# A recommender tower kernel: other order of loads and work in its first microseconds, and in its last layer

### What is the reference?

```python
e = jnp.stack([tbl_0[ids[:, 0]], ..., tbl_32[ids[:, 32]]], axis=1)      # 1024 x 33 x 128
row, col = np.triu_indices(33, k=1)                                      # 528 pairs
inner = e[:, row] * e[:, col]
fm = relu(einsum('bpd,ad->bpa', inner, attn_W) + attn_b)
scores = einsum('ba,bpa->bp', gnn, fm)
attn = softmax(scores, axis=1)
attn_output = einsum('bp,bpd->bd', attn, inner) * 100.0
h = concatenate([gnn, attn_output, gnn], axis=1)
h = maximum(h @ W_top1 + b_top1, 0.0)        # 384 -> 512
h = maximum(h @ W_top2 + b_top2, 0.0)        # 512 -> 256
y = h @ W_top3                               # 256 -> 1
```

### What was edited?

At the head: the table bases are loaded on ScalarE's queue; the gnn features are loaded only once the first four gathers have landed, and the tower's weights once block 1 has. TensorE runs 40 matmuls of the identity with itself ahead of its first transposes. Sets 0 and 1 are not split: both of their halves are plain fp32 matmuls (`WHOLE`). The product of set 0 is formed in two halves, and the sum of two parts of w1 moves to a later place on VectorE. At the tail: VectorE copies two of the last tile's four diagonal groups and GpSimd the other two; the last layer's outputs for the first 896 rows are computed in one job on four column groups, 224 rows on each, in place of two jobs of 448 columns; their stores are issued ahead of the last 128 rows' layers.

```diff
@@ sizes, tower jobs @@
+    WHOLE = 2
+    WARM_UP = 40
+    LANE = (BATCH - P) // GROUPS
...
-        TOWER_JOBS = (first[0] + second[0] + first[1] + second[1]
-                      + first[2] + third[0] + second[2] + third[1] + third[2])
+        lanes = [(slice(0, BATCH - P), 2, 0)]
+        TOWER_JOBS = (first[0] + second[0] + first[1] + second[1] + third[0] + lanes + third[1] + third[2])
...
+        def formed(s):
+            return s + 2
+        def split(s):
+            return s - WHOLE + 1
@@ sync @@
             sp.dma_start(ids_raw[:, :], ids_cols).then_inc(index_loaded, 16)
-            sp.dma_start(base[:, :], table_base).then_inc(index_loaded, 16)
             sp.dma_start(attn_w[:, :], attn_w_t).then_inc(consts_loaded, 16)
             sp.dma_start(attn_bias[:, :], attn_b).then_inc(consts_loaded, 16)
-            sp.dma_start(gnn[:, :], gnn_t).then_inc(consts_loaded, 16)
+            for v in range(BSETS):
+                sp.wait_ge(first_gathered[v], 16)
+            sp.dma_start(gnn[:, :], gnn_t).then_inc(gnn_loaded, 16)
+            block_landed(sp, 1)
             sp.dma_start(w1[:, :, :], w_top1.rearrange("(k p) n -> p k n", p=P)).then_inc(tower_loaded, 16)
...
+            flat = out.rearrange("b o -> o b")
+            sp.wait_ge(layer_copied, TOWER_JOBS.index(lanes[0]) + 1)
+            for g in range(GROUPS):
+                sp.dma_start(flat[:, LANE * g:LANE * (g + 1)], result[TSETS * g:TSETS * g + 1, :]).then_inc(stored, 16)
             sp.wait_ge(layer_copied, len(TOWER_JOBS))
-            sp.dma_start(out.rearrange("b o -> o b"), result[:, :]).then_inc(stored, 16)
+            sp.dma_start(flat[:, BATCH - P:BATCH], last_result[:, :]).then_inc(stored, 16)
@@ gpsimd @@
+            nc.gpsimd.memset(gnn_col[:, :, :, :, :], 0.0).then_inc(ident_zeroed, 1)
             pool.wait_ge(index_ready, 2)
...
-            nc.gpsimd.memset(gnn_col[:, :, :, :, :], 0.0).then_inc(ident_zeroed, 1)
             pool.wait_ge(ident_zeroed, 2)
-            pool.wait_ge(consts_loaded, 48)
+            pool.wait_ge(gnn_loaded, 16)
...
-            fill_diag(TILES - 1)
+            fill_diag(TILES - 1, range(2, GROUPS))
@@ vector @@
+                parts = 2 if s == 0 else 1
+                rows = GROUPS // parts
+                for part in range(parts):
...
+                    nc.vector.tensor_tensor(to.rearrange("p (g k i) -> p g k i", g=rows, k=SHIFTS),
+                                            left, right, ALU.mult).then_inc(product_ready, 1)
...
             product(1)
-            remainder(0)
             wrap_first(2)
             wrap_first(3)
-            dve.wait_ge(tower_loaded, 80)
-            nc.vector.tensor_tensor(w1[:, 0, :], w1[:, 0, :], w1[:, 2, :], ALU.add).then_inc(w1_summed, 1)
...
-                remainder(e + 1)
+                if e + 1 >= WHOLE:
+                    remainder(e + 1)
...
+                if e == 2 * BSETS:
+                    dve.wait_ge(tower_loaded, 80)
+                    nc.vector.tensor_tensor(w1[:, 0, :], w1[:, 0, :], w1[:, 2, :], ALU.add).then_inc(w1_summed, 1)
...
             softmax_turn(T)
+            dve.wait_ge(weights_turned, TILES)
+            dve.wait_ge(final_filled, TBLOCKS * T)
+            for g in range(2):
+                q = slice(TSETS * g, TSETS * (g + 1))
+                nc.vector.tensor_copy(diag[q, :, g, :], normed_t[q, :, :].rearrange("p i t -> p t i")).then_inc(
+                    last_diag_ready, 1)
@@ scalar @@
+            act.dma_start(base[:, :], table_base).then_inc(index_loaded, 16)
...
-            make_high(0)
...
-                make_high(e + 1)
+                if e + 1 >= WHOLE:
+                    make_high(e + 1)
@@ tensor @@
+                if s < WHOLE:
+                    pe.wait_ge(product_ready, formed(s))
+                    for c in range(3):
+                        last = nc.tensor.matmul(main_psum[:, at + c, 0:CHUNK], attn_w[:, :],
+                                                x[:, s % X_RING, HALF + CHUNK * c:HALF + CHUNK * (c + 1)],
+                                                start=True, stop=True)
+                    last.then_inc(main_done, 1)
+                    return
...
-                    pe.wait_ge(diag_ready, GROUPS * (T + 1))
+                    pe.wait_ge(diag_ready, GROUPS * (T + 1) - (2 if T == TILES - 1 else 0))
+                    if T == TILES - 1:
+                        pe.wait_ge(last_diag_ready, 2)
...
             pe.wait_ge(ident_made, 1)
+            for _ in range(WARM_UP):
+                nc.tensor.matmul(main_psum[:, 0, 0:P], ident[:, :], ident[:, :], start=True, stop=True)
             transpose_last(0, scores_psum[:, 1, 0:P])
...
+                bank = main_psum[:, job % TOWER_BANKS, :]
+                if layer == 2 and cols.stop - cols.start > P:
+                    for k in range(HIDDEN2 // P):
+                        for g in range(GROUPS):
+                            last = nc.tensor.matmul(bank[TSETS * g:TSETS * g + 1, 0:LANE], w3[:, k:k + 1],
+                                                    h2[:, k, LANE * g:LANE * (g + 1)], start=k == 0,
+                                                    stop=k == HIDDEN2 // P - 1)
+                    last.then_inc(layer_filled, 1)
+                    return
```

More of the change, by code:

```diff
@@ L83, in dlrm_tower_kernel @@
         total = sb("total", [P, 3])
-        result = sb("result", [1, BATCH])
+        result = sb("result", [P, LANE])
+        last_result = sb("last_result", [1, P])
         x_flat = x[:, :, :].rearrange("p s n -> p (s n)")
@@ L95, in dlrm_tower_kernel @@
         consts_loaded = sem("consts_loaded")
+        gnn_loaded = sem("gnn_loaded")
         tower_loaded = sem("tower_loaded")
@@ L131, in dlrm_tower_kernel @@
         diag_ready = sem("diag_ready")
+        last_diag_ready = sem("last_diag_ready")
         final_filled = sem("final_filled")
@@ L173, in dlrm_tower_kernel @@
         first, second, third = tower_jobs
-        TOWER_JOBS = (first[0] + second[0] + first[1] + second[1]
-                      + first[2] + third[0] + second[2] + third[1] + third[2])
+        lanes = [(slice(0, BATCH - P), 2, 0)]
+        TOWER_JOBS = (first[0] + second[0] + first[1] + second[1] + third[0] + lanes + third[1] + third[2])
         TOWER_EARLY = len(first[0] + second[0])
         TOWER_BETWEEN = TOWER_EARLY + len(first[1] + second[1])
-        TOWER_LAST = TOWER_JOBS.index(third[0][0])
+        TOWER_LAST = TOWER_BETWEEN
         TOWER_BANKS = 3
@@ L207, in _ @@
             sp.dma_start(b2[:, :], b_top2).then_inc(tower_loaded, 16)
+            flat = out.rearrange("b o -> o b")
+            sp.wait_ge(layer_copied, TOWER_JOBS.index(lanes[0]) + 1)
+            for g in range(GROUPS):
+                sp.dma_start(flat[:, LANE * g:LANE * (g + 1)], result[TSETS * g:TSETS * g + 1, :]).then_inc(stored, 16)
             sp.wait_ge(layer_copied, len(TOWER_JOBS))
-            sp.dma_start(out.rearrange("b o -> o b"), result[:, :]).then_inc(stored, 16)
-            sp.wait_ge(stored, 16)
+            sp.dma_start(flat[:, BATCH - P:BATCH], last_result[:, :]).then_inc(stored, 16)
+            sp.wait_ge(stored, 16 * (GROUPS + 1))
         @block.gpsimd
@@ L246, in set_columns, with fill_diag @@
                     "p (v g) -> p v g", g=GROUPS)).then_inc(gnn_ready, 1)
-            def fill_diag(T):
+            def fill_diag(T, groups=range(GROUPS)):
                 pool.wait_ge(weights_turned, T + 1)
@@ L257, in fill_diag @@
                     pool.wait_ge(last_gathered[t % 2], 16 * (t // 2 + 1))
-                for g in range(GROUPS):
+                for g in groups:
                     q = slice(TSETS * g, TSETS * (g + 1))
-                    wait(pool, diag_ready, GROUPS * T + g)
+                    wait(pool, diag_ready, GROUPS * T + g - groups[0])
                     nc.gpsimd.tensor_copy(diag[q, :, g, :], normed_t[q, :, :].rearrange("p i t -> p t i")).then_inc(
@@ L315, in product @@
                 if s >= X_RING:
-                    dve.wait_ge(main_done, 2 * (s - X_RING) + 1)
-                    dve.wait_ge(low_made, s - X_RING + 1)
+                    if s - X_RING < WHOLE:
+                        dve.wait_ge(main_done, 2 * (s - X_RING) + 2)
+                    else:
+                        dve.wait_ge(main_done, 2 * (s - X_RING) + 1)
+                        dve.wait_ge(low_made, split(s - X_RING))
                 row = FIELD_RING * BROWS * WRAPPED
                 start = ((n % FIELD_RING) * BROWS + GROUPS * v) * WRAPPED
[L321 to L324, removed]
+                parts = 2 if s == 0 else 1
+                rows = GROUPS // parts
+                for part in range(parts):
+                    at = start + part * rows * WRAPPED
+                    left = bass.AP(fields, at, [[row, P], [WRAPPED, rows], [0, SHIFTS], [1, FIELDS]])
+                    right = bass.AP(fields, at + 1, [[row, P], [WRAPPED, rows], [1, SHIFTS], [1, FIELDS]])
```

(42 more changed lines are left out.)

### Where does the old version spend its time?

The page is one execution under the profiler, slowest core; times in us unless marked ns, Lnnn a source line. Parts: engine busy times, 40 slices in busy tenths (PEclk is TensorE's granted clock), DMA queues, the critical chain, the costliest instruction groups (busy, mean ns, idle before and its releaser), DMA issues.

```text
span 1293.1 us, 21899 instructions
## 1 busy us (share of the span) xinstructions
PE 1246.0 (96%) x8820; PEld 878.7 (68%) x8820; DVE 1061.4 (82%) x725; ACT 904.2 (70%) x1007; POOL 655.6 (51%) x432
## 2 busy tenths in 40 slices
PE   4999999999999999999999999999999999999998
PEld 2666666777667776777667677677766777677765
DVE  5877788888988889888898889988898888988843
ACT  4777776777777777777767777677777777777752
POOL 7845448345475446744475533944546544651010
PEclk9999999999999999999999999999999999999999
DMA  3100000000000000000000000000000000000000
GB/s 92 28 18 15 15 13 18 13 15 17 9 20 18 14 13 11 22 13 17 17 11 18 15 13 15 15 15 15 17 10 17 17 13 13 10 21 6 1 1 1
DMA packets 10628, 20.76 MB, mean 16 GB/s; under 512 B 5025, under 2 KB 5793, under 8 KB 10530
## 3 DMA queue, kind: packets, MB, share of 16 engines
q0 software_dynamic: 8448, 17.32, 5.2%
q1 hardware_dynamic: 2082, 2.05, 0.5%
HBM read 19.34 MB, written 0.00 MB: 15 GB/s over the span
## 4 chain that ended last, share of the span: by engine, by line
PE 83%; DVE 7%; issue 5%; ACT 3%; DMA 1%; POOL 1%; POOLq 0%; DVEq 0%; SPq 0%; ACTq 0%
PE main_psum L548 32%; PE scores_psum L579 16%; PE main_psum L564 10%; PE main_psum L566 9%; PE main_psum L565 9%; PE main_psum L591 4%; DVE x L323 4%; DVE low L330 3%; PE main_psum L605 2%; ACT fm L445 2%; PE main_psum L650 2%; ACT weights L482 1%; POOL diag L261 0%; DMA emb<-table,index 0%; DVE neg_max L355 0%
## 5 line engine op out<-in xcount | busy, mean ns | idle before, releaser
L445 ACT ACTIVATE fm<-main_psum,attn_bias 128x1056 f32<-128x1056 f32 x512 | 582.7, 1141 | 313.4 <-PE main_psum L566 209.7
L323 DVE TENSOR_TENSOR x<-fields 128x2112 f32<-128x2112 f32 x256 | 616.5, 2413 | 158.4 <-PE main_psum L548 152.9
L216 POOL DMA_INDIRECT emb<-table,index x256 | 488.8, 1909 | 69.5 <-issue 61.1
L548 PE MATMUL main_psum<-x,attn_w 128*128 128x352 f32 x1536 | 508.6, 467 | 10.4 <-ACT fm L445 7.6
L548 PEld LDWEIGHTS main_psum<-x,attn_w 128*128 128x128 f32 x1536 | 279.2, 190 | 130.4 <-ACT fm L445 10.6
L330 DVE TENSOR_TENSOR low<-x,high 128x1056 fp32r<-128x1056 f32 x256 | 336.3, 1353 | 4.2 <-ACT high L453 4.2
L564 PE MATMUL main_psum<-high,attn_w_high 128*128 128x352 f32 x768 | 292.2, 381 | 21.5 <-DVE low L330 19.6
L453 ACT ACTIVATE high<-x 128x1056 fp32r<-128x1056 f32 x256 | 275.7, 1077 | 22.9 <-DVE x L323 22.9
L579 PE MATMUL scores_psum<-fm,gnn_col 128*32 128x264 f32 x4096 | 254.4, 389 | 0.0
L566 PE MATMUL main_psum<-low,attn_w_high 128*128 128x352 f32 x768 | 250.2, 326 | 0.0
L565 PE MATMUL main_psum<-high,attn_w_low 128*128 128x352 f32 x768 | 249.6, 325 | 0.0
(11 more groups left out here) (52 smaller groups left out, 303.5 us busy)
## 6 DMA issues: line engine op xcount, KB each, us to landing
emb<-table,index POOLq DMA_INDIRECT x256, 3.6
w<-w_top SPq DMA_DIRECT2D x1, 768.0 KB
gnn<-gnn_t SPq DMA_DIRECT2D x1, 512.0 KB, 3.7
w<-w_top SPq DMA_DIRECT2D x1, 512.0 KB
ids_raw<-ids_cols SPq DMA_DIRECT2D x1, 132.0 KB, 2.1
last_emb<-table,index POOLq DMA_INDIRECT x8, 4.5
attn_w<-attn_w_t SPq DMA_DIRECT2D x1, 64.0 KB, 2.0
base<-table_base SPq DMA_DIRECT2D x1, 1.0 KB, 1.9
```

The costliest lines, as they stand in the source:

```text
L216: nc.gpsimd.indirect_dma_start(out=emb[:, n % EMB_RING, v, :], out_offset=None, in_=table, in_offset=bass.IndirectOffsetOnAxis(ap=index[:, ...
L323: nc.vector.tensor_tensor(x[:, s % X_RING, :].rearrange("p (g k i) -> p g k i", g=GROUPS, k=SHIFTS), left, right, ALU.mult).then_inc(produ ...
L445: nc.scalar.activation(fm[:, s % FM_RING, HALF * part:HALF * (part + 1)].rearrange("p (c n) -> p c n", c=3), main_psum[:, at:at + 3, 0:CHU ...
L548: last = nc.tensor.matmul(main_psum[:, at + c, 0:CHUNK], attn_w[:, :], x[:, s % X_RING, CHUNK * c:CHUNK * (c + 1)], start=True, stop=True)
```

### How long did it take before?

| | us |
|---|---|
| time, median of 3 runs | 1294.67 (1294.04 to 1294.91) |
| profiled execution, its own time | 1294.92 |
| its span | 1293.1 |
| TensorE matmuls busy | 1246.0 (96%) |
| VectorE busy | 1061.4 (82%) |
| ScalarE busy | 904.2 (70%) |
| GpSimd busy | 655.6 (51%) |
| share of TensorE in the chain that ended last | 83% |

### What was expected?

TensorE, busy without a gap over nearly all the span, was taken as the bound, so only its ends count: 1294.7 - 3.0 (head) - 3.7 (tail) = 1288.0 us, 8 times in 10 between 1285.0 and 1291.3.

### Faster or slower?

Run time stayed within half a per cent, down by 0.41%.

| | before | after |
|---|---|---|
| time, median of 7 runs each, us | 1294.52 | 1289.69 |
| lowest to highest, us | 1292.37 to 1295.93 | 1287.80 to 1290.05 |
| ratio to before (95% interval) | | 0.9959 (0.9948 to 0.9970) |
| profiled execution, its own time, us | 1294.92 | 1288.18 |
| its span, us | 1293.1 | 1286.4 |

The kernel became faster by 4.8 us (median) or 5.3 us (ratio). The seven times after lie on two levels: three from 1287.80 to 1288.18 us at a mean granted clock of 0.997, four from 1289.69 to 1290.05 us at 0.996. The profiled execution is of the lower level; the two profiled executions are 6.74 us apart.

The account below looks back on a forecast made before the run.

Parts of the forecast that it names:

- The diagonal: Tail: GpSimd's four copies last 8.15 us, two 4.1; TensorE has tower jobs until 1261.9, so only 1.54 us idle goes.
- The last layer on four column groups: Tail: two last-layer jobs of 3.0 us become eight 224-column matmuls, four side by side, 0.8 us; 2.2 us less.
- The identity matmuls: Head: 40 new matmuls end near 12 us and hold up first transposes; first product near 13.1 us against 12.70.
- the way to no gain: Head: identity matmuls stay slow, end near 18.5 us, put everything back 6.5 us; with delayed gathers, 1295 us.
- the earlier lookups being given away: Head: identity matmuls, no longer the lookups, hold up the first transposes, so first product starts near 13.1 us against 12.70.
- Block 1's transposes: Head: TensorE reaches them near 24.2 us in place of 27.20; the same chain follows, so the head brings 3.0 us.
- The sum: Whole kernel: head 3.0 us and tail 3.7 us taken from 1294.7 us give 1288.0 us.

### Why was the prediction right in its direction and its tail, and too large in its sum?

The main cause of the gain is the tail part. Alone on the old head it brought the kernel from 1294.68 to 1289.20 us (ratio 0.9962, 0.9948 to 0.9975), and the trace shows where: 1.71 us in front of the last tile's weighted sum, most of it TensorE's wait for the diagonal, and 2.49 us of last-layer work. The whole change measured 1289.69 us (ratio 0.9959, 0.9948 to 0.9970). The head part alone measured 1293.06 against 1294.91 us (ratio 0.9989, 0.9979 to 0.9998). On top of the tail part the head shows no gain in the times, 1289.69 against 1289.20 us; its 2.06 us are seen in the traces only.

- *The diagonal was forecast to give only TensorE's 1.54 us of idle time, not the 4 us that GpSimd saves.* Right: 1.71 us. TensorE has 12.1 us of tower jobs in front of the weighted sum, and the diagonal is now ready before they end. GpSimd's two copies take 5.77 us beside VectorE's, where four alone take 8.15 us, so the forecast 4.1 us for two was too small. This costs nothing, as they still end ahead of TensorE. The Trainium skill, page "GPSIMD Engine Reference", section "1. Specifications", lists GpSimd's SBUF interfaces as shared with VectorE, with contention beside some kinds of VectorE instruction; the trace agrees that GpSimd is slowed, with 2.9 against 2.0 us a copy, and does not show whether VectorE's copies are of those kinds.
- *The last layer on four column groups was forecast to save 2.2 us.* Right in its mechanism, a little small: eight matmuls of 224 columns take 0.87 us in place of 3.0 us of 448-column ones, and up to the issue of the last store the end is 2.49 us shorter.
- *The identity matmuls were forecast to end near 12 us and to hold up the first product until 13.1 us.* Right: 12.35 and 13.29 us, so the way to no gain that was named, all 40 at the slow pace until 18.5 us, did not come. With them in front, the later large loads bring nothing: with the loads at once the first product came at 13.44 us and the kernel took 1287.97 us.
- *The prediction counted that as the earlier lookups being given away.* For the first product this is so: without the identity matmuls it starts at 8.97 us. For what follows it is open. In the one profile without them block 1's transposes come at 26.79 us against 25.14: VectorE's products now run beside GpSimd's gathers, which take 2.0 to 2.3 us each in place of 0.95 us, and TensorE waits 4.47 us for the one behind them. But the median was 1288.75 us and the spread from 1283.65 to 1292.49 us, and the fastest run, at a granted clock of 1.000, lies 4.15 us under the fastest of the changed kernel. That the identity matmuls pay is not shown.
- *Block 1's transposes were forecast at 24.2 us, a head gain of 3.0 us.* Mis-sized: they come at 25.14 us, 2.06 us early. The wraps of block 0 let set 0's second half start at 18.87 us and not at 18.4, and set 1's second half waits 0.49 us for a ReLU that ScalarE runs only behind the high part of set 2. Leaving out the splitting of sets 0 and 1 is worth about 1.25 us of the 2.06: so much longer it took from the first product to these transposes with the two sets split, compared at the same fall of the clock.
- *The term that was missing is TensorE's clock behind short pauses.* In every profile but that of a kernel whose pauses were filled with identity matmuls the granted clock falls from 1.00 to 0.50, the lower of its two levels (2.4 and 1.2 GHz), for a few us at a pause of TensorE. The loop has seven pauses of 1.8 to 1.9 us, one in each tile but the first, and one or two of them in a run bring such a fall, costing about 1.5 us each. The new head warms TensorE early and then leaves it idle for 2.2 us at 17 us. The changed kernel's one profile shows no fall there, but in three kernels with these identity matmuls, profiled once each (loads at once, sets split, old tail), the clock fell there; with the loads at once and with the old tail block 1's transposes came 1.04 and 1.07 us later for it. Both of these had only one fall in the loop, where the changed kernel and the kernel before had two each, so over the whole kernel they lost nothing by it. Of 27 runs with the new head and its pauses none had a mean clock above 0.997; of 26 runs of the kernel before seven were at 0.999, and with the tail part alone two of five. With the pauses filled by identity matmuls the clock was 1.000 in all five runs and the spread 0.5 us, at 1289.03 us, as the fillers cost as much as they saved. The Trainium skill, page "TensorE: Matmul & The Clock Gate", section "HAM oscillation — how this bites in real kernels", tells of waits between groups of matmuls that bring the array back to the lower rate, waits for a DMA of 3 to 5 us there; the traces agree in kind, and here pauses of 1.9 us were enough in two of the changed kernel's seven.
- *The sum.* The terms gave 6.7 us, and the two profiled executions, both at a mean clock of 0.997 and with two falls each, are 6.74 us apart. That the two figures agree is luck: two errors cancelled (head 0.9 us too large; tail 0.5 us too small, and 0.3 us between). The medians are only 4.8 us apart, since four of the changed kernel's seven runs are on the upper level, at 0.996. The profiles with two falls all have 0.997, the one with none 1.000 and the one with three, of which one is longer, 0.995, so 0.996 stands for a further fall; this is an estimate, as no run of the changed kernel at that level was profiled, and where in the kernel that fall lies is open. A fall in the head by itself does not make the upper level: with the loads at once the profiled run had one and took 1287.57 us.

### What carries over to other kernels?

Cost the ends of a kernel by TensorE's own queue of work there: sharing out a copy or advancing a load is worth only the idle time that it ends. One-row matmuls that follow each other belong side by side on column groups, as they stand at the very end of the chain. If TensorE is warmed with dummy matmuls, look for the next pause behind them as well, and compare runs with their granted clocks beside them before a microsecond is put down to an edit: here the fastest and the slowest run of the kernel without the identity matmuls lie 8.8 us apart.

### What did the runs show of the hardware that was not expected?

- The spread between runs of one kernel is largely the clock: in nine runs of the kernel before, three at 0.999 took 1292.39 to 1293.56 us, four at 0.996 took 1295.52 to 1296.21 us.
- At the start of the kernel before, the rows give a granted clock of 1.00 while a plain 352-column matmul takes 1.14 us (3.43 us for three), 1.8 times its later 0.65 us. There the durations tell the pace and the clock column does not.
- An indirect gather of 128 rows takes GpSimd 0.95 us while VectorE is idle, and 2.0 to 2.3 us while VectorE multiplies two tensors from SBUF, in the kernel without the identity matmuls.
- In the changed kernel's loop, two remainders of VectorE beside GpSimd's diagonal copies took 6.18 us, against 2.41 us for the next two; TensorE's pause of 1.87 us ends with the first of these, for which it waits:

```profile
343.44 10.24 POOL L282 COPY diag<-normed_t 32x1056 f32<-32x1056 f32 x3
345.53 6.18 DVE L360 TENSOR_TENSOR low<-x,high 128x1056 fp32r<-128x1056 f32 x2
...
358.09 2.41 DVE L360 TENSOR_TENSOR low<-x,high 128x1056 fp32r<-128x1056 f32 x2
```
